# A three-stage transformer on one core: setup loads by rows, four score masks written by the activation engine, and gate and up products side by side

## What was changed

Three things at once. In the opening the identifiers and the mask are loaded by rows and turned into columns by small transposes on TensorE, the loads of constants and weights stand in another order, and the masks' transfer by single elements is gone. In the encoder ScalarE writes the masks of heads 7, 8, 9 and 11 of the second score pass into their banks by copies, and TensorE only adds the scores; this pass takes three banks by turns instead of two; the first score pass begins with banks 2 and 3 instead of 0 and 1, and the turned input uses bank 2, in both attention stages. In the experts a gate piece always stands beside an up piece, with three banks for each instead of two.

```diff
--- before.py
+++ after.py
 PROD = (6, 10, 13)
+WRITTEN = {6: (7, 8, 9), 10: (11,)}
+WRITTEN_HEADS = (7, 8, 9, 11)
 LEAD = 2
...
-        kb_i = sb("kb_i", [P, NT], I32)
         kb = sb("kb", [P, NT + T], F32)
-        amc = sb("amc", [P, NT], F32)
...
+        ids_raw = sb("ids_raw", [B, S], I32)
+        idf = sb("idf", [B, S], F32)
+        neg = sb("neg", [B, S], F32)
+        keepf = sb("keepf", [B, S], F32)
...
+        eye_in, ids_ps, cols_ps = sem("eye_in"), sem("ids_ps"), sem("cols_ps")
+        by_column = lambda x: x.rearrange("p (b t) -> p t b", t=T)
+        ids_cols, keep_cols, am_cols = (x.rearrange("p (t b) -> p t b", t=T) for x in (
+            bank[1][3][:, 0:NT], bank[1][2][:, 0:NT], bank[1][2][:, NT:2 * NT]))
...
             if F:
                 ph.wait(pe, "mx", F.s, F.it, 5)
             ph.wait(pe, "x0" if causal else "h_in", s, G.it)
-            ph.inc(pe_transposes((h1 if causal else hcur)[s], bank[s][0]), "hT_ps", s)
+            ph.inc(pe_transposes((h1 if causal else hcur)[s], bank[s][2]), "hT_ps", s)
 
...
@@ -379,13 +384,13 @@
                 ph.wait(pe, "xp", s, F.it)
             if h == 0:
                 ph.wait(pe, "v", s, F.it)
-            if h == 0 and K:
+            if h == 2 and K:
                 ph.wait(pe, "y" if causal else "r2", K.s, K.it, 0)
-            if h == 1:
+            if h == 3:
                 ph.wait(pe, "h1T", s, F.it, 0)
             if h >= 4 and h % 2 == 0:
                 ph.wait(pe, "mx", s, F.it, h // 2 - 1)
-            dst = bank[s][h % 4]
+            dst = bank[s][(h + 2) % 4]
...
+        def keys_bank(ph, s, h):
+            return bank[s][(0, 1, 3)[h % 3] if ph is tok else h % 2]
+
         def pe_scores2(ph, pe, K, V, h, kcols):
 
+
             s = K.s
+            written = ph is tok and h in WRITTEN_HEADS
+            ahead = 3 if ph is tok else 2
             if h == 1 and V:
                 ph.wait(pe, "qk", V.s, V.it)
             if h == 0:
                 ph.wait(pe, "mT", s, K.it)
             if h == 0 and ph is tok:
                 ph.wait(pe, "ms", s, K.it)
-            if h >= 2:
-                ph.wait(pe, "p", s, K.it, h - 1)
-            dst = bank[s][h % 2]
-            pe_mask(ph, dst, mseq[s] if ph is tok else maskb[:, 3, :])
+            dst = keys_bank(ph, s, h)
+            if written:
+                ph.wait(pe, "wm", s, K.it, WRITTEN_HEADS.index(h) + 1)
+            elif h >= ahead:
+                ph.wait(pe, "p", s, K.it, h + 1 - ahead)
+            if not written:
+                pe_mask(ph, dst, mseq[s] if ph is tok else maskb[:, 3, :])
             for t, (c0, f0, w) in enumerate(kcols):
                 last = nc.tensor.matmul(dst[:, c0:c0 + w], kT[s][:, h, t * P:(t + 1) * P],
                                         qT[s][:, h, f0:f0 + w], start=False,
-                                        stop=(t == T - 1), skip_group_check=ph is not tok)
+                                        stop=(t == T - 1), skip_group_check=ph is not tok or written)
             ph.inc(last, "sc2", s)
...
-                ph.inc(nc.scalar.activation(pT[s][:, h % NPT, :], bank[s][h % 2][:, 0:SCOLS], ACT.Exp, scale=SCALE), "p", s)
+                ph.inc(nc.scalar.activation(pT[s][:, h % NPT, :], keys_bank(ph, s, h)[:, 0:SCOLS], ACT.Exp, scale=SCALE), "p", s)
+                for later in WRITTEN.get(h, ()) if ph is tok else ():
+                    ph.wait(act, "p", s, K.it, later - 2)
+                    ph.inc(nc.scalar.copy(keys_bank(ph, s, later)[:, 0:SCOLS], mseq[s][:]), "wm", s)
...
             ph.wait(act, "hT_ps", G.s, G.it)
-            ph.inc(nc.scalar.copy(hTa[G.s][0:DC], bank[G.s][0][0:DC, :]), "hT", G.s)
+            ph.inc(nc.scalar.copy(hTa[G.s][0:DC], bank[G.s][2][0:DC, :]), "hT", G.s)
...
 
             s = F.s
             ph.wait(dve, "sc1", s, F.it, 2 * p + 2)
-            src, at = banks[s][:, 2 * (p % 2):2 * (p % 2) + 2, :], slice(2 * p, 2 * p + 2)
+            src, at = banks[s][:, 2 - 2 * (p % 2):4 - 2 * (p % 2), :], slice(2 * p, 2 * p + 2)
...
@@ -1226,9 +1243,11 @@
             link(nc.vector.tensor_scalar(neg[:], idf[:], 0.0, float(V), ALU.is_lt, ALU.mult))
             link(nc.vector.tensor_tensor(idf[:], idf[:], neg[:], ALU.add))
             link(nc.vector.tensor_scalar(idf[:], idf[:], 0.0, float(V - 1), ALU.max, ALU.min))
-            nc.vector.tensor_copy(ids[:, 0:NT], idf[:]).then_inc(ids_ok, 1)
+            dve.wait_ge(ids_ps, 1)
+            nc.vector.tensor_copy(by_column(ids[:, 0:NT]), ids_cols).then_inc(ids_ok, 1)
             link(nc.vector.memset(mw[0][:], 0.0))
             dve.wait_ge(mask_in, 16)
+            nc.vector.tensor_scalar(keepf[:], mi[:], 0, None, ALU.is_gt)
             link(nc.vector.tensor_scalar(mw[0][:, W:W + S], mi[:], 0, None, ALU.is_gt))
...
-        def setup_dve(dve):
-            dve.wait_ge(c_in, 16 * 7)
+        def keys_dve(dve):
+
+            dve.wait_ge(cols_ps, 1)
+            nc.vector.memset(live[:, NT:], 1.0)
+            nc.vector.tensor_scalar(by_column(live[:, 0:NT]), am_cols, -1.0, 1.0, ALU.mult, ALU.add)
+            nc.vector.tensor_copy(by_column(amp[:]), am_cols)
+            nc.vector.memset(kb[:, NT:], 0.0).then_inc(c_ok, 1)
+            nc.vector.tensor_scalar(by_column(kb[:, 0:NT]), keep_cols, -NEG_KEY, NEG_KEY, ALU.mult, ALU.add).then_inc(c_ok, 1)
+
+        def masks_dve(dve):
+            dve.wait_ge(eye_in, 16)
             nc.vector.tensor_copy(eyeb[:], eye[:]).then_inc(c_ok, 1)
+            dve.wait_ge(c_in, 16 * 3)
+            dve.wait_ge(c_ok, 7)
+            nc.vector.tensor_tensor(by_column(amp[:]), by_column(amp[:]), far[:, SCOLS:].unsqueeze(2).to_broadcast([P, T, NT // T]), ALU.mult)
             nc.vector.tensor_copy(maskb[:], maskf[:]).then_inc(c_ok, 1)
-            nc.vector.memset(kb[:, NT:], 0.0).then_inc(c_ok, 1)
-
-            nc.vector.tensor_scalar(kb[:, 0:NT], kb_i[:], 0, -NEG_KEY, ALU.is_gt, ALU.mult).then_inc(kb_ok, 1)
-            nc.vector.memset(live[:, NT:], 1.0)
-            nc.vector.tensor_scalar(live[:, 0:NT], amc[:], -1.0, 1.0, ALU.mult, ALU.add)
-            nc.vector.tensor_tensor(amp[:].rearrange("p (b t) -> p b t", t=T), amc[:].rearrange("p (b t) -> p b t", t=T),
-                                    far[:, SCOLS:].unsqueeze(1).to_broadcast([P, NT // T, T]), ALU.mult)
-            dve.wait_ge(kb_ok, 3)
-            nc.vector.tensor_scalar(kb[:, 0:NT], kb[:, 0:NT], NEG_KEY, None, ALU.add).then_inc(c_ok, 1)
             dve.wait_ge(c_ok, 9)
...
-                sp.dma_start(ids_raw[:], a["x"].rearrange("b (t p) -> p (b t)", p=P), allow_slow_non_contiguous=True).then_inc(ids_in, 16)
+                sp.dma_start(ids_raw[:], a["x"]).then_inc(ids_in, 16)
+                sp.dma_start(eye[:], a["c_eye"]).then_inc(eye_in, 16)
                 sp.dma_start(mi[:], a["mask"]).then_inc(mask_in, 16)
                 sp.dma_start(pos[:], a["emb_pos"].rearrange("(t p) d -> p t d", p=P)).then_inc(row_in, 16)
                 sp.dma_start(lnw[:], a["emb_ln"].to_broadcast([P, 2 * D])).then_inc(row_in, 16)
-                sp.dma_start(eye[:], a["c_eye"]).then_inc(c_in, 16)
-                sp.dma_start(maskf[:], a["c_masks"].rearrange("m p c -> p m c")).then_inc(c_in, 16)
-                sp.dma_start(far[:], a["c_far"]).then_inc(c_in, 16)
-                sp.dma_start(rope[:], a["c_rope"]).then_inc(c_in, 16)
-                sp.dma_start(kb_i[:], a["mask"].rearrange("b (t p) -> p (b t)", p=P), allow_slow_non_contiguous=True).then_inc(c_in, 16)
-
-                def set_up():
+
+                def constants_in():
+                    sp.dma_start(maskf[:], a["c_masks"].rearrange("m p c -> p m c")).then_inc(c_in, 16)
+                    sp.dma_start(far[:], a["c_far"]).then_inc(c_in, 16)
+                    sp.dma_start(rope[:], a["c_rope"]).then_inc(c_in, 16)
+
+                def windows_out():
                     sp.wait_ge(first, FIRST_LINKS)
                     for c, f0, w in BAND_COLS:
                         sp.dma_start(am_d[0:B, c:c + w], mw[0][:, f0:f0 + w]).then_inc(am_st, 16)
                         sp.dma_start(am_d[B:B + NST, c:c + w], mw[0][0:NST, f0:f0 + w]).then_inc(am_st, 16)
-                    sp.wait_ge(am_st, 64)
-                    for t in range(T):
-                        c = BAND_COLS[t][0] + t * P - BAND_COLS[t][1]
-                        sp.dma_start(amc[:].rearrange("p (b t) -> p b t", t=T)[:, :, t], am_d[0:B, c:c + P].rearrange("b p -> p b"),
-                                     allow_slow_non_contiguous=True).then_inc(c_in, 16)
...
                 def half(G, V, F, K, B, load=None, embedded=False, X=None):
 
+
                     if F:
                         load_residual(F)
                     if V:
                         transposes(V, K)
+                    if X:
+                        store_rows(X)
                     if G:
                         load_hidden(G, embedded)
                     if F:
-                        sp_maxima(tok, sp, F, c_in, 112)
```

(160 more changed lines are left out.)

## The computation

```python
h = layer_norm(emb_word[input_ids] + emb_pos[:S][None], emb_ln_s, emb_ln_b)
for l in range(4):
    q, k, v = (heads(h @ W + b) for W, b in projections[l])
    scores = where(allowed, q k^T / sqrt(16), -1e9)      # |i - j| <= 64 and mask[j] > 0
    a = softmax(scores) v
    h = layer_norm(h + a @ Wo[l] + bo[l], ln1_s[l], ln1_b[l])
    f = gelu(h @ W1[l] + b1[l])
    h = layer_norm(h + f @ W2[l] + b2[l], ln2_s[l], ln2_b[l])
h = h + causal_attention(_layernorm(h))
x = _layernorm(h)
topk_score, topk_ids = top_k(sigmoid(x @ gate_weight.T).T, 1024)
xg = x[topk_ids]
out = (silu(xg Wg^T) * (xg Wu^T)) Wd^T * topk_score      # for each of 16 experts
h = h + scatter_add(out) + (silu(x @ Ws_g.T) * (x @ Ws_u.T)) @ Ws_d.T
```

## The kernel as it stood

| what | before |
|---|---|
| median of 3 runs | 5412.76 us |
| the profiled execution's own time | 5388.73 us |
| its span | 5386.9 us |
| TensorE busy | 5019.4 us (93%) |
| VectorE busy | 3503.2 us (65%) |
| ScalarE busy | 2570.7 us (48%) |
| GpSimd busy | 1158.5 us (22%) |
| span up to 130 us: TensorE busy, granted clock | 46.34 us, 0.87 |
| 130 to 4130 us: TensorE busy, granted clock | 3884.67 us, 0.99 |
| 4700 to 5390 us: TensorE busy, granted clock | 672.57 us, 0.99 |

### Its profile

One profiled execution on the slowest core, in us unless ns is written; L12 is line 12 of the kernel. 1 busy time (PEld: TensorE's weight loads), 2 busy tenths in 40 slices (PEclk: granted clock), 3 DMA queues, 4 the chain that ended last, 5 costly groups with the idle time before them and its releaser, 6 DMA issues. The chain is left out here.

```text
span 5386.9 us, 119439 instructions
## 1 busy us (share of the span) xinstructions
PE 5019.4 (93%) x41842; PEld 3994.9 (74%) x41842; DVE 3503.2 (65%) x8996; ACT 2570.7 (48%) x5128; POOL 1158.5 (22%) x1094
## 2 busy tenths in 40 slices
PE   3999999999999999999999999879999953999999
PEld 2888888788888788888788888657777742777777
DVE  5788876666766666676666666477777745434432
ACT  1555555555555555555555555445555530111111
POOL 2222221111111111111111111100000001545453
PEclk8999999999999999999999999989999986999999
DMA  6555544444444444444444444244444420333332
GB/s 111 103 109 110 110 105 98 104 92 91 91 92 100 101 97 95 95 92 91 110 91 91 92 96 96 72 86 98 98 96 94 96 74 17 66 86 81 72 89 42
DMA packets 1283818, 488.72 MB, mean 91 GB/s; under 512 B 1086931, under 2 KB 1270352, under 8 KB 1283696
## 3 DMA queue, kind: packets, MB, share of 16 engines
q1 hardware_dynamic: 1255952, 450.23, 38.2%
q0 software_dynamic: 27744, 36.92, 4.2%
HBM read 162.63 MB, written 60.28 MB: 41 GB/s over the span
## 5 line engine op out<-in xcount | busy, mean ns | idle before, releaser
L641 ACT ACTIVATE pT<-banks 128x384 f32<-128x384 f32 x1920 | 923.5, 490 | 781.2 <-PE banks L410 769.7
L859 DVE TENSOR_REDUCE mx<-banks 128x4 f32<-128x768 f32 x768 | 718.9, 949 | 292.9 <-PE banks L391 292.8
L373 PE MATMUL banks<-maskb,eyeb 128*128 128x384 bf16 (+1 forms) x2304 | 720.6, 313 | 96.3 <-DMA qkT<-stack 30.4
L1086 POOL TENSOR_TENSOR rstd<-ve,half 128x2 f32<-128x2 f32 x288 | 211.8, 735 | 2762.7 <-DVE ve L768 2762.7
L391 PE MATMUL banks<-qkT 128*128 128x192 bf16 (+2 forms) x3840 | 635.1, 248 | 0.0
L410 PE MATMUL banks<-qkT 128*128 128x192 bf16 (+2 forms) x3840 | 633.2, 247 | 0.0
L509 PE MATMUL banks<-w,pT 128*128 128x192 f32 x3072 | 554.5, 330 | 0.0
L509 PEld LDWEIGHTS banks<-w,pT 128*128 128x128 f32 x3072 | 492.7, 190 | 42.5 <-issue 21.9
L373 PE MATMUL banks<-mseq,eyeb 128*128 128x384 bf16 x1536 | 504.5, 328 | 14.2 <-DMA qkT<-mrT 9.0
L1958 PE MATMUL ps_g<-exp_xT,exp_wg 64*128 64x512 f32 x1152 | 474.1, 592 | 1.0 <-ACT exp_xT L1731 1.0
L495 PE MATMUL banks<-nT,w 128*128 128x256 f32 x1920 | 471.2, 381 | 3.6 <-ACT nT L657 1.3
(11 more groups left out here) (209 smaller groups left out, 8762.5 us busy)
## 6 DMA issues: line engine op xcount, KB each, us to landing
hcur<-hbuf SPq DMA_DIRECT2D x162, 192.0 KB, 2.6
resid<-hbuf SPq DMA_DIRECT2D x160, 192.0 KB, 2.5
amb<-am_d SPq DMA_DIRECT2D x130, 192.0 KB, 3.1
hbuf<-hout SPq DMA_DIRECT2D x128, 192.0 KB, 2.0
exp_wg<-in_ewg SPq DMA_DIRECT2D x16, 768.0 KB
exp_wu<-in_ewu SPq DMA_DIRECT2D x16, 768.0 KB
exp_wd<-in_ewd SPq DMA_DIRECT2D x16, 576.0 KB
xs<-xr SPq DMA_DIRECT2D x32, 272.0 KB, 2.2
```

What stands on the lines that cost most here:

```text
L373: nc.tensor.matmul(part(dst), eyeb[:], part(mask), start=True, stop=ph is not tok)
L641: ph.inc(nc.scalar.activation(pT[s][:, h % NPT, :], bank[s][h % 2][:, 0:SCOLS], ACT.Exp, scale=SCALE), "p", s)
L859: last = nc.vector.tensor_reduce(mx[s][:, :, at].rearrange("p t h -> p h t"), src[:, :, 0:SCOLS].rearrange("p h (t k) -> p h t k", t=T), A ...
```

## Forecast, written ahead of the run

The prediction took TensorE to bound the token layers (97% busy) and the experts, with the opening waiting for a transfer. Its terms, 28 + 48 + 8 + 24 = 108 us less, gave 5305 us, between 5260 and 5345.

## Timing with the edit

Change in run time: -2.5%.

The changed kernel took 5278.27 us (median of 4 runs, 5275.06 to 5279.88) against 5414.45 us of the kernel before in the same comparison: a ratio of 0.9748, 95% interval 0.9731 to 0.9765, 136 us less. Its profiled execution took 5275.06 us. That one errs to the other side, but by less: the kernel's seven executions timed beside it have a median of 5409.82 us, 7.7 us lower.

The account below looks back on a forecast made before the run.

Parts of the forecast that it names:

- the four places of the gain: Opening 28 us, token layers' masks 48, first scores ahead of the residual sum 8, experts 24.
- Masks written by ScalarE: Token layers, 128 half turns: four fewer masks save 0.66 us each, 84 us; about 0.28 returns as waiting, leaving 48.
- First scores ahead of the residual sum: Token layers: the new bank order lets the first scores pass ahead of the residual sum, another 8 us.
- Experts: Gate and up matmuls: pairing gains 2.3 us per expert, gate ending last costs about 0.8; 1.5 left, 24 us over 16.
- the forecast's mechanism: Experts: pairing gate and up from the first matmul takes 144 matmuls from 33.13 to 30.8 us.
- Opening: Before the token layers: loading by rows and turning on TensorE, with earlier identifiers and later weight loads, saves 28 us.
- The wait for single elements: Opening: VectorE's 23.80 us wait for the transfer of amc, with TensorE's set-up behind it, goes.
- The strongest way to the other side: Token layers: copies and exponentials hold TensorE over 1.2 us per half turn, clock falls: about 5480 us; chance of slower 0.05.

Follow-up runs that it names:

- That one: The kernel before, unchanged, profiled a second time: 5417.5 us.
- first profile: The kernel before, unchanged, in the profiled execution that the prediction read: 5388.73 us.

## Looking back

### Why the prediction was right on the whole, and which terms were mis-sized

The forecast was 5305 us, between 5260 and 5345; measured 5278.27. The direction, the four places of the gain and the range held. The main cause is that TensorE bounds the encoder and the experts (in the encoder of the kernel before it was busy for 3311.6 of 3346 us), and the change takes work and standing time out of exactly those: between a profile of the kernel before and one of the changed kernel the encoder gave 77.5 us, the selection and experts 38.6 and the opening 25.4. With one part undone at a time the kernel took 38.9 us more (masks), 30.4 (order of banks), 34.2 (experts) and 18.1 (opening). These add up to 121.6 of the 136 us; no run separates the other 15.

- Masks written by ScalarE: 84 us of TensorE's work less 36 returned as waiting, 48 us. This step held. TensorE's steps follow at 0.164 us, so four masks are 0.66 us per half turn, and two waits for VectorE's row maxima give back 0.07 + 0.22 = 0.29 us, where 0.28 was forecast. The reason is as argued: a maximum, the centring of the layer norm and a second maximum stand in a fixed order on VectorE, and TensorE, with fewer steps, comes round before they are done. Without the writing both waits were gone and the pass took 0.33 us more; 38.9 us in all, against 48. ScalarE was no obstacle: three copies in a row took 1.30 us, in the pause that the probability products leave.
- First scores ahead of the residual sum, by which VectorE reads the bank that the first score pass had begun with: 8 us. This term was mis-sized: with the old order of banks the kernel took 30.4 us more, 0.29 us per half turn. The step had taken the small idle time that the list of waits puts down to the sum, 10.0 us in the whole first profile. That list counts from the end of the matmul before, which the records model: a step lasts 0.33 us in them while the next starts after 0.164. From start to start the step at the pass's beginning came 0.42 or 0.51 us after its forerunner in the kernel before, 0.26 or 0.35 too late. The Trainium skill, "Perfetto Trace Analysis", section "Summary: the profiler window per engine type", says that TensorE's window runs to an estimated end; the trace agrees, since neighbouring matmuls overlap by half.
- Experts: 33.13 us of products would be 30.8 when paired from the first, less 0.8 for the gate that ends last, so 1.5 us per expert or 24 us. With the old products alone put back the kernel took 34.2 us more, but only about half of that is the forecast's mechanism. The sixteenth expert, which has no standstill in either kernel, shows it by itself: from the first gate product to the product that follows, it took 34.05 us with the old products and 32.98 with the new, 1.07 less where 1.5 was forecast. The wait for VectorE's last product, with the gate ending last, grew by 0.60 us there (0.85 to 1.45; 0.8 was forecast), and the products themselves gained 1.67 (2.3 was forecast). Sixteen times 1.07 is 17 us, an estimate. The other 17 us were not forecast, and that they came is luck: in experts 2 to 14 the products took on average 35.1 us before and 32.5 after, 2.6 less, and the turn of the next input 2.73 instead of 2.37, 0.36 more: 2.2 net, twice what the sixteenth expert gained. TensorE stands still in each of them, in most from some 23 us on, and less with the new products. Before, the standstill made an expert's products 1.2 to 2.8 us longer than 33.13; after, its late places sum to 0.5 to 1.6 us. Why it is there, and why it became shorter, stays open. The profile read for the prediction was of an execution without it, some 25 us under the kernel's own median; a second profile of the same kernel, at 5417.5 us, had it. Taking the changed kernel's profile and that first profile alone, the experts seemed to bring 3 to 6 us, and that reading was wrong. The Trainium skill, "TensorEngine Tiling (Array Packing)", section "Gotcha 1: PSUM Pressure", has different row tiles write to different banks; the trace agrees as far as it goes, since a gate and an up piece in banks of their own started 0.01 us apart and a pair took 0.43 us, but no run let two row tiles write one bank at the same time. Before, the first four matmuls of an expert, all of gate and without a partner, took 1.98 us.
- Opening: 28 us. The wait for single elements went as forecast: with the opening alone put back TensorE turned the first input at 52.40 us, in the changed kernel at 24.73. But undone alone the opening is worth 18.1 us. The lead of 35 us that the first scores had was not kept: it was 23.5 us at the first residual sum. VectorE, TensorE's next supplier, stood behind a gather for the embedding, and TensorE waited 11.00 us for its maxima. The forecast followed the removed wait and not what stands next in VectorE's order.

So the bank order's term was too small by nearly a factor of four, those of the masks, the pairing and the opening were too large, and a shorter standstill that nobody had forecast brought about as much as the pairing. That the total came out near, 108 us forecast and 136 measured, is in part luck. The strongest way to the other side, copies that starve TensorE until its clock falls, did not occur: in the encoder the changed kernel's granted clock was 0.99.

### What to carry to other kernels

On an engine whose records overlap, price a wait from start to start against the usual pitch, not by the idle time in the list of waits. When work is taken off the bounding engine, add up the fixed sequence of the engine that feeds it between two of its hand-overs: where that sum exceeds the shortened time, the difference comes back as waiting. And where a profile's own time lies apart from the median of the timed runs, take a second profile before reading small differences from it.

### What the runs showed of the hardware that was not expected

TensorE stood still at nearly the same place of each expert in the loop but the first (mostly 22.85 us in with the old products and 22.86 with the new, at times some 2.6 us later), in the old and the new code and with TensorE's loop written out, but not in one whole profiled execution of the kernel before. The part behind the causal stage's last residual sum took 1048.3 us with it and 1012.9 without, in two profiles of the same kernel, 25.5 of the 35.4 us in experts 2 to 14; its cause was not found. ScalarE's copy of a 128x384 bf16 mask into PSUM took 0.484 us, and three in a row 1.30.
